# Sharing a message's row arithmetic between ScalarE and VectorE: whole message scaled on ScalarE, fused multiply-add per tile on VectorE

## What was changed

ScalarE scales all five tiles of `b*row` instead of three, and increments its semaphore after each tile. VectorE no longer multiplies `u` by `a`, scales two tiles and adds in three operations; for each tile it waits for ScalarE's semaphore, increments a semaphore as the carrier of that wait, and computes `u = a*u + w` in one operation with `a` as a scalar per partition. The state's sum (L1285) goes ahead of these, the release of the gather buffer behind them.

```diff
-SCAN_VECTOR_TILES = 2
...
-                        for k in range(SCAN_VECTOR_TILES, GROUP):
-                            ins = A.activation(w_rows[:, k, :], ring0[:, j, r, k, 0:D], ACT.Identity, scale=r_ba[:, k:k + 1])
-                        ins.then_inc(rows_scaled, 1)
+                        for k in range(GROUP):
+                            A.activation(w_rows[:, k, :], ring0[:, j, r, k, 0:D], ACT.Identity, scale=r_ba[:, k:k + 1]
+                                         ).then_inc(rows_scaled, 1)
...
-                        did.did(V.tensor_tensor(u, u, spread(r_ab[:, 0, :], 2, D), ALU.mult))
-                        dve.wait_ge(factor_ready, step * RANKS + (r + 1))
-                        m_u = did.did(V.tensor_tensor(w_h[:, mine], hs[:, mine], spread(ba[:, mine], 2, D), ALU.mult))
                         did.did(V.tensor_tensor(r_v1[:, :, :], st(0, 4), spread(r_ab[:, 0, :], 1, 4), ALU.mult))
                         m = did.did(V.tensor_tensor(r_v2[:, :, :], v, spread(r_ab[:, 1, :], 1, 4), ALU.mult))
-                        did.need(dve, m_u)
-
-                        dve.wait_ge(rows_scaled, step * RANKS + (r + 1))
-                        V.memset(r_hu[:, 0:1], 0.0).then_inc(scan_free, 1)
                         did.need(dve, m)
                         m_st = did.did(V.tensor_tensor(st(0, 4), r_v1[:, :, :], r_v2[:, :, :], ALU.add))
-                        m_u = did.did(V.tensor_tensor(u, u, w_h, ALU.add))
+                        for k in range(GROUP):
+                            dve.wait_ge(rows_scaled, step * (RANKS * GROUP) + (r * GROUP + k + 1))
+                            V.sem_inc(vector_go, 1)
+                            m_u = did.did(V.scalar_tensor_tensor(out=u[:, k, :], in0=u[:, k, :], scalar=r_ab[:, 0, k:k + 1],
+                                                                 in1=w_h[:, k, :], op0=ALU.mult, op1=ALU.add))
+                        V.memset(r_hu[:, 0:1], 0.0).then_inc(scan_free, 1)
```

More of the change, by code:

```diff
@@ L1130, in _ @@
             def _(dve):
-                mine = slice(0, SCAN_VECTOR_TILES)
                 n = dve.value_load(counts[0:1, 3:4], min_val=1, max_val=ITEMS // 2 - 2)
```

## What the kernel has to compute

```python
def mobius_add(x, y):
    x2 = jnp.sum(x * x, axis=-1, keepdims=True)
    y2 = jnp.sum(y * y, axis=-1, keepdims=True)
    xy = jnp.sum(x * y, axis=-1, keepdims=True)
    num = (1.0 + 2.0 * xy + y2) * x + (1.0 - x2) * y
    den = 1.0 + 2.0 * xy + x2 * y2
    return num / jnp.maximum(den, EPS)
...
messages = mobius_add(x[src], -x[dst])

def body(out, em):
    m, idx = em
    return (out.at[idx].set(mobius_add(out[idx], m)), None)
out0 = jnp.zeros((n, d), dtype=x.dtype)
total, _ = jax.lax.scan(body, out0, (messages, dst))
```

## Baseline

| what | value |
|---|---|
| time, median of 3 runs | 5074.05 us (5073.27 to 5077.95) |
| time of the profiled execution | 5089.15 us |
| its span | 5087.4 us |
| VectorE busy | 3391.7 us (67%), 12441 instructions |
| ScalarE busy | 1328.3 us (26%), 3455 instructions |
| GpSimd busy | 2771.7 us (54%), 2864 instructions |
| gathers of the scan, L1087 | 520 of 972 ns |
| scalings on ScalarE, L1117 | 312 of 391 ns |

### One profiled run, no edit

One profiled execution on the slowest core, in us unless ns is written; L12 is line 12 of the kernel. 1 busy time (PEld: TensorE's weight loads), 2 busy tenths in 40 slices (PEclk: granted clock), 3 DMA queues, 4 the chain that ended last, 5 costly groups with the idle time before them and its releaser, 6 DMA issues. The chain is left out here.

```text
span 5087.4 us, 72473 instructions
## 1 busy us (share of the span) xinstructions
PE 1999.6 (39%) x10841; PEld 1645.1 (32%) x10841; DVE 3391.7 (67%) x12441; ACT 1328.3 (26%) x3455; POOL 2771.7 (54%) x2864
## 2 busy tenths in 40 slices
PE   1000000000034343334444344443488697786883
PEld 0000000000023333223333223333367476575673
DVE  6651888888867676766666666666566566565664
ACT  1210111111223332211111001111155365464562
POOL 1475665655056565417777247776067175373672
PEclk9999999999955555565555565555699798897996
DMA  1011333343033333313333133333166364463661
GB/s 38 21 10 36 46 45 44 44 45 44 3 77 78 74 78 73 69 48 104 105 105 104 31 96 105 105 105 87 39 193 165 86 189 114 140 188 69 184 176 39
DMA packets 458064, 432.55 MB, mean 85 GB/s; under 512 B 285152, under 2 KB 362745, under 8 KB 457376
## 3 DMA queue, kind: packets, MB, share of 16 engines
q0 software_dynamic: 117728, 289.15, 24.4%
q1 hardware_dynamic: 340162, 141.76, 11.5%
HBM read 377.66 MB, written 52.93 MB: 85 GB/s over the span
## 5 line engine op out<-in xcount | busy, mean ns | idle before, releaser
L1623 POOL DMA_INDIRECT rows<-table,sources x1344 | 1300.8, 968 | 960.5 <-DMA sources<-source_ranks 561.5
L1671 PE MATMUL ps<-pv,ident 128*128 128x136 f32 (+1 forms) x2688 | 713.1, 445 | 1157.1 <-DVE pv L1766 1156.4
L2162 POOL DMA_INDIRECT rows<-table,sources x768 | 737.3, 960 | 699.5 <-DMA sources<-source_ranks 476.8
L1671 PEld LDWEIGHTS ps<-pv,ident 128*128 128x128 f32 x2688 | 608.9, 324 | 1256.7 <-DVE pv L1766 1256.7
L1087 POOL DMA_INDIRECT stage<-table,slot x520 | 505.4, 972 | 329.9 <-DMA slot<-slots 167.2
L903 PE MATMUL ps<-ident,htile 128*128 128x128 f32 x250 | 50.5, 350 | 1376.8 <-ACT htile L878 1366.7
L903 PEld LDWEIGHTS ps<-ident,htile 128*128 128x128 f32 x250 | 38.7, 182 | 1386.6 <-ACT htile L878 1369.4
L1636 ACT ACTIVATE pv<-dif 128x16 f32<-128x16 f32 x336 | 77.9, 232 | 1508.0 <-DVE dif L1754 1507.8
L1732 DVE TENSOR_TENSOR prod<-rows,stage 128x512 f32<-128x512 f32 x224 | 155.1, 692 | 362.8 <-issue 248.1
L2183 PE MATMUL ps<-stage,query_now 128*128 128x400 f32 x768 | 306.8, 527 | 84.8 <-ACT query_now L2276 84.7
L2359 DVE TENSOR_TENSOR prod<-rows,stage 128x512 f32<-128x512 f32 x192 | 133.0, 693 | 185.8 <-issue 140.1
(11 more groups left out here) (484 smaller groups left out, 5623.2 us busy)
## 6 DMA issues: line engine op xcount, KB each, us to landing
x_all<-edge_bias SPq DMA_DIRECT2D x192, 400.0 KB
rows<-table,sources POOLq DMA_INDIRECT x2112, 2.8
edge_bias<-stage SPq DMA_DIRECT2D x28, 800.0 KB
table<-stage SPq DMA_DIRECT2D x150, 128.0 KB
sources<-source_ranks SPq DMA_DIRECT2D x528, 2.0 KB, 1.8
stage<-table,slot POOLq DMA_INDIRECT x520
slot<-slots SPq DMA_DIRECT2D x336, 4.0 KB
slot<-slots SPq DMA_DIRECT2D x192, 2.0 KB
```

Source lines behind the costliest of these rows:

```text
L1623: G.indirect_dma_start(out=rows[:, j, r, 0:table.shape[1]], out_offset=None, in_=table, in_offset=bass.IndirectOffsetOnAxis(ap=sources[:, ...
L1671: mm = nc.tensor.matmul(ps[:, j % 2, 0:W], ident[:, :], pv[:, j, r, 0:W], start=(r == 0), stop=(r == RANKS - 1))
L2162: G.indirect_dma_start(out=rows[:, j, r, 0:table.shape[1]], out_offset=None, in_=table, in_offset=bass.IndirectOffsetOnAxis(ap=sources[:, ...
```

## Forecast, written ahead of the run

VectorE's dependent chain was taken to set the scan's pace; 78 ranks x 0.13 us plus 26 first ranks x 0.08 us less their copy's delay were summed as 12 us, 9 kept after gathers: 5065 us, range 5048 to 5084.

## On the chip

Change in run time: +0.13%.

| what | before | after |
|---|---|---|
| time, median of 20 runs | 5077.31 us (5070.73 to 5083.68) | 5083.34 us (5078.73 to 5089.71) |
| ratio | | 1.0013, 95% interval 1.0007 to 1.0019 |
| span of the profiled execution | 5087.4 us | 5080.0 us |
| VectorE busy in 500 to 1300 us, the scan | 692.3 us | 660.9 us |
| ScalarE busy in 500 to 1300 us | 116.7 us | 173.6 us |

The changed kernel is slower by 0.13%, about 6 us. The time lies inside the stated range, at its upper end, but the kernel became slower where it was forecast to become faster. VectorE lost 31 us of busy time in this window, which holds most of the scan (the scan ends at about 1323 us, not at 1300), and none of it came off the end. The profiled execution of before (5089.15 us) lies above all 20 timed ones, so the two spans can't be subtracted; what follows reads the scan alone.

A forecast was written before the change was run, and what follows sets the result against it.

The forecast's parts named there:

- the stated range: Whole kernel's time: 5048 to 5084 us around a forecast of 5065 us.
- The stretch of a rank that decides: Scan, from factor `ba` to the first operation behind the row arithmetic: 2.15 us instead of 2.28, about 0.13 us less.
- VectorE's saving mostly turns into waiting: Scan's row arithmetic: of nearly 1 us saved on VectorE, about 0.13 us is left in a rank.
- Five scalings: ScalarE in a rank: start 0.20 us after `ba`, take 0.39 + 4 x 0.295 = 1.57 us, end at 1.77 us.
- the sum of what follows the last scaling: End of a rank's stretch: 0.10 us wake-up and marker, 0.22 us last multiply-add, 0.06 us release.
- The rival in the prediction: Scan's multiply-adds: about 0.36 us a tile, stretch 0.1 us longer in 104 ranks, about 5085 us; slower by over 0.2%: 0.22.
- The copy of the ranks: Step's first rank: ScalarE copies ranks ahead of the scalings, mostly hidden before, now delaying all five; 0.08 us.
- The gathers: Scan: buffer released about 0.7 us later and a faster chain meets gathers earlier; gain cut from 12 to 9 us.

## Looking back

### Why the prediction was wrong

**The main cause.** A time of 5065 us was forecast, 9 us of gain, and 5083.34 us against 5077.31 us were measured, 6 us of loss. Handing all five tiles to ScalarE took 31 us of work from VectorE between 500 and 1300 us, and VectorE then waited for ScalarE instead. The stretch of a rank that decides, from the factor to the first operation behind the row arithmetic, went from 2.30 to 2.33 us in the mean of 104 ranks: 3.7 us longer in all, where 12 us less were forecast. So there was no gain to pay for a side effect, the later release of the gather buffer. Put alone into the old scan, in a kernel that ends behind the scan, it raised the time from 1410.92 to 1414.80 us, nearly as much as the whole change did (1415.46 us). A second one is ScalarE's copy of the ranks, which stands ahead of a step's first scalings: with it moved ahead of the wait for the factor, the changed kernel fell from 1415.46 to 1411.95 us. The two add up to more than the loss of 4.5 us in the cut kernel. The rest is offset elsewhere in the trace, mostly by a pause that moved (below); that split is read from one trace of each kernel, in which the turns of the loop alone differ by 4.0 us, and is not shown by a run.

**What was right.** VectorE's saving mostly turns into waiting: it now waits 130 times for a scaling, 32.6 us in all. Five scalings take 1.57 us, as forecast. The Trainium skill, "ScalarE: Activation LUTs", section "What ACT_TABLE_LOAD costs", states 186 ns + 0.833 ns per column for an ACTIVATE with immediates, about 93 ns more for a pointer operand, and an overlap of about 93 ns back to back. An estimate from it, 386 ns each and 293 ns apart, agrees with the trace's 389 ns and 0.29 us.

**The step that failed** is the sum of what follows the last scaling: 0.10 us for wake-up and marker, 0.22 us for the last multiply-add, 0.06 us for the release, 0.38 us together. The trace has 0.54 us in the mean, 0.16 us more in each of 104 ranks: 16 us, which is the whole way from 12 us saved to 3.7 us lost. It has three parts. First, wake-up and marker: no row read before showed 0.10 us, and the last multiply-add starts 0.145 us behind the end of its scaling where nothing disturbs it. From its start to the next operation there are 0.28 us, as reckoned for multiply-add and release together, but by luck: without VectorE's release 0.27 us are left, so the multiply-add is longer than 0.22 us and the release costs almost nothing. Together that makes 0.42 us instead of 0.38, 4 us in all ranks. Second, the 26 first ranks of a step have 0.60 us, 5 us more in all: there the multiply-adds start 0.39 and then 0.31 us apart, though the scalings have ended. What holds them is open. Third, the second and fourth rank of every other step, 26 ranks, have 0.68 us, 7 us more in all, because of a pause of about 0.3 us among their multiply-adds that no scaling explains.

**The third part is not a loss of the whole scan.** The old scan made a pause of 0.30 us ahead of one operation (L1199) in the last rank of every step, outside the stretch, two in each turn of the loop; the changed one does not pause there, and makes two in each turn among the multiply-adds. The part ahead of the factor in a step's last rank became 0.35 to 0.42 us shorter, 9.8 us in 26 steps, and 7 us came in behind the scalings. Such pauses belong to places in VectorE's program: with six instructions put ahead of the old scan, the pause moved to another line, six places earlier, and the time stayed. When ScalarE released the gather buffer instead of VectorE, the pauses left the multiply-adds, the stretches fell by 7.8 us, and that kernel became no faster. That these are the same pauses is inferred from their number and size; no run separates them from the change itself.

**The rival in the prediction** was that a tile costs VectorE 0.36 us because each marker holds the next multiply-add until the one ahead of it has ended. That is not what happened: with the scalings done, multiply-adds of 0.35 us start 0.26 us apart behind a pause, so they overlap, and in a third rank five take 1.55 us, 0.30 us apart, which is ScalarE's pace. The rival's time, about 5085 us, came close to the measured 5083.34 us by luck.

**The copy of the ranks** was priced at 0.05 us of a first rank's gain. In the first rank the stretch went from 2.41 to 2.54 us instead of falling by 0.08, and moving the copy gave back 3.5 us. It was seen as a delay of ScalarE, and indeed its 0.17 us came whole onto the path, since all five scalings stand behind it. That it lay mostly hidden before is doubtful: the old first rank took 2.41 us too, against 2.22 to 2.28 us of the others. The move was not tried in the old scan, so how much of the 3.5 us belongs to the change is not shown.

**The gathers** were given about 3 us. That was right in kind and too small: waits for them grew from 15.8 to 22.5 us in the kernels cut behind the scan. The release was reckoned 0.7 us later and came 1.0 us later, at 2.35 us behind the factor instead of 1.38, and every second step then waits. Moved to 3.95 us in the mean it made every step wait and cost 26 us; moving it back to 2.07 us gave nothing measurable, and with ScalarE's release at 1.80 us every second step still waited. So the delay is shown to cost time in the old scan and when it is large; that an earlier release would remove the waits of the changed scan is not shown.

The Trainium skill, "VectorE: DVE Perf Modes", section "Rules for kernel authors", advises not to fuse chained VectorE operations for speed but to keep their number small. No run here tests that: three operations over 640, 256 and 640 columns became five fused ones of 128 and VectorE's busy time fell, while its path got no shorter because it waited for ScalarE.

### What to carry to other kernels

When work moves to another engine, price the hand-back as carefully as the work: here 0.16 us behind the last hand-over, times 104, was all the difference between the gain reckoned and the loss measured in that stretch. Read such a mean by kinds of turn before explaining it: here half of the ranks were nearly as reckoned, and part of the rest was a pause that had stood elsewhere before. Look at what else stands ahead of the work in the other engine's queue, and at which buffer's release moves with it; a gather stream with little slack (here a release 0.94 us later turned 5 waits into 14) gives no warning before it runs out. When the difference is smaller than the spread of the whole kernel, cut the kernel behind the stage and time that.

### What the runs showed of the hardware that was not expected

- A multiply-add of 128 columns with a scalar per partition took 352 ns, starting 0.26 us apart behind a pause with all its inputs ready, and 0.31 us apart in the first rank of each step, where they were ready as well; a two-input dot product of as many columns took 286 ns and started 0.22 us apart.
- VectorE paused for about 0.30 us at fixed places of the scan's program; six instructions more ahead of the scan moved the pause by six places, and it shifted again with other edits. The queue that loads instructions moved more for the changed scan, here between 490 and 1320 us of the two whole kernels (packets, MB, share of 16 engines), before and then after:

```profile
q14 instruction: 76, 0.62, 0.3%
```

```profile
q14 instruction: 88, 0.72, 0.3%
```

  The 12 packets more are about one for each of the 13 turns of the loop. That the pauses are waits for such packets was not tried.
- The 13 turns of the loop took 59.9 to 66.1 us in four traces of the old scan and 59.3 to 69.2 us in six of the changed one. What sets this is open.
